# Queries one turn ahead, the last inner block one turn behind, and x in three slots, in a fused cross-attention and ternary feed-forward kernel

### What does this kernel compute?

```python
def attention(query, ctx, mask):                 # query = layernorm(x)
    q, k, v = heads(query @ Wq.T), heads(ctx @ Wk.T), heads(ctx @ Wv.T)
    scores = einsum('bhqd,bhkd->bhqk', q, k) / sqrt(32)
    weights = softmax(where(mask == 0, -1e12, scores))
    return merge(einsum('bhqk,bhkd->bhqd', weights, v)) @ Wo.T

def bitlinear(x, w):
    # x to integers by 127 / max |row|, w to -1, 0, 1 by mean |w|, both scaled back
    return einsum('bsi,oi->bso', act_quant(x), weight_quant(w))

x = x + tanh(g_xattn) * attention(layernorm(x), ctx, mask)
y = layernorm(x)
h = silu(bitlinear(y, w_gate)) * bitlinear(y, w_up)
out = x + tanh(g_ffn) * bitlinear(h, w_down)
```

### Which lines change?

The queries, the row maxima and their copy into q_stack (the new part Q) are taken one turn ahead of the scores that use them, in the turn before. The fourth inner block of the feed-forward ends one turn later: its quantisation, transpose, down product and output are the new part E. All five engines' orders are written anew for this; the last turn has parts H and I for the same pieces, and the first has R. x lies in three slots; the attention's result is written over it, and the buffer x2 is gone. Scores use banks 4 and 5 in turn, queries, maxima and weighted sums 6 and 7, the output projection 4 and 5. High and low values lie side by side in one tensor, so that a batch takes 12 transfers of values in place of 24; the columns that the first matmul of a weighted sum used to clear with stored zeros are cleared by a matmul of its own. Waits follow the new order. Part of the diff:

```diff
 TENSOR_ORDER = """
-    F:gu00 A:q00 F:gu01 A:q10 A:q20 F:gu02 A:s00 F:gu03 A:q30 F:gu10 A:s01 A:s10 A:s11 F:gu11 A:s20 A:s21 F:gu12
-    A:s30 A:s31 F:gu13 A:mT00 F:gu20 F:down00 A:sc00 A:sc01 A:sc02 F:gu21 A:sc03 A:sc04 A:sc10 F:gu22 A:sc11
-    A:pv00 A:sc12 A:pv01 F:gu23 A:sc13 A:pv02 F:gu30 A:pv03 A:sc14 F:down10 A:pv10 F:gu31 A:pv11 F:gu32 A:pv12
-    F:gu33 A:pv13 A:wo00 A:wo10 F:down20 A:wo20 A:wo30 F:down30
+    F:gu00 A:sc00 A:sc01 F:gu01 A:sc02 A:sc03 A:sc04 F:gu02 A:sc10 F:gu03 A:pv00 A:pv01 A:sc11 A:pv02 F:gu10
+    A:sc12 E:down30 A:sc13 A:sc14 A:pv03 F:gu11 F:gu12 A:pv10 A:pv11 F:gu13 F:gu20 A:pv12 A:pv13 A:wo00 A:wo10
+    F:down00 A:wo20 F:gu21 F:gu22 F:gu23 Q:q00 Q:q10 Q:q20 Q:q30 A:wo30 Q:s00 F:gu30 Q:s01 F:down10 Q:s10 Q:s11
+    Q:s20 Q:s21 F:gu31 Q:s30 F:gu32 Q:s31 F:gu33 Q:mT00 F:down20
...
 SYNC_ORDER = """
-    A:qd00 A:qd10 A:qd20 A:qd30 F:tH00 A:qs00 A:qs10 A:m00 F:tH10 A:ta00 A:ta01 A:ta02 A:ta03 N:tx00 A:ta10
-    A:ta11 F:tH20 F:down00 A:ta12 N:tx10 A:ta13 F:tH30 N:tx20 A:tz00 F:down10 N:tx30 A:x00 A:kv00 A:vl00 A:vl10
-    A:vl20 A:tz10 F:down20 A:tz20 A:vl30 A:vl40 F:down30 A:kv10 A:tz30
+    E:tH30 A:ta00 A:ta01 A:x00 A:ta02 A:ta03 A:ta10 A:ta11 F:tH00 N:tx00 A:ta12 N:tx10 N:tx20 N:tx30 E:down30
+    F:down00 A:ta13 Q:qd00 A:tz00 A:vl00 A:vl10 Q:qd10 F:tH10 A:vl20 A:tz10 Q:qd20 Q:qd30 A:vl30 A:vl40 A:kv10
+    Q:qs00 F:tH20 F:down10 Q:kv00 Q:m00 Q:qs10 F:down20 A:tz20 A:tz30
 """
...
+FRONT = "AMNRQW", {"A": 0, "M": 0, "R": 0, "N": 1, "Q": 1, "W": None}
+BACK = "EAFHGI", {"E": NG - 3, "A": NG - 1, "F": NG - 2, "H": NG - 2, "G": NG - 1, "I": NG - 1}
+
+
+def second():
+
+    return "ANQF", {"A": 1, "N": 2, "Q": 2, "F": 0}
+
+
+def middle(g):
+
+    return "ANQFE", {"A": g, "N": g + 1, "Q": g + 1, "F": g - 1, "E": g - 2}
...
-        v_hi = sb("v_hi", [CR, 2, sum(VHW)], f16)
-        v_lo = sb("v_lo", [CR, 2, sum(VLW)], f16)
+        v = sb("v", [CR, 2, V_AT[CH]], f16)
+        v_none = sb("v_none", [CR, (HH - len(SPANS[0])) * HW], f16)
...
-        xbig = sb("xbig", [P, 3 * TT * DM], f32)
-        xs = xbig[:, 0:2 * TT * DM].rearrange("p (u t d) -> p u t d", u=2, t=TT)
-        x2 = xbig[:, 2 * TT * DM:].rearrange("p (t d) -> p t d", t=TT)
+        xbig = sb("xbig", [P, 3 * TT * DM + 32], f32)
+        xs = xbig[:, 0:3 * TT * DM].rearrange("p (u t d) -> p u t d", u=3, t=TT)
...
-        at32 = sb("at32", [P, TT, 2 * P], f32)
+        at32 = sb("at32", [P, 2, 2 * P], f32)
...
             def load_v(b, cc):
                 for i, (h_, key, row, n) in enumerate(SPANS[cc]):
-                    for tile, dram, at, w in ((v_hi, v_hi_dram, VH_AT[cc], HW), (v_lo, v_lo_dram, VL_AT[cc], DH)):
-                        sp.dma_start(tile[row:row + n, :, at + i * w:at + (i + 1) * w],
-                                     dram[key:key + n, b, h_::HH, :]).then_inc(v_in, 16)
+                    sp.dma_start(v[row:row + n, :, V_AT[cc] + i * VW:V_AT[cc] + (i + 1) * VW], v_dram[key:key + n, b, h_::HH, :]).then_inc(v_in, 16)
...
             def q_save(g, cc, _):
+                if g:
+                    sp.wait_ge(q_in[cc // 2], 16 * 3 * g)
                 sp.wait_ge(q_lo_ready, g * KC + (cc + 1))
                 sp.dma_start(q_dram[cc], q_parts[:, cc, :, :]).then_inc(q_saved[cc // 2], 16)
 
             def q_rows(g, hf, _):
                 if g == 0:
                     sp.wait_ge(q_weights, 2)
+                else:
+                    sp.wait_ge(st_mm, (g - 1) * NCH + CH * (hf + 1))
                 sp.wait_ge(q_saved[hf], 16 * 2 * (g + 1))
...
             def load_x(g, _, __):
 
-                if g + 2 < NG:
-                    sp.wait_ge(x2_ready, g * TT + TT)
-                    sp.wait_ge(x_in, 16 * (g + 2))
-                    sp.dma_start(xs[:, g % 2, :, :], x_v[g + 2]).then_inc(x_in, 16)
-
-            pieces = {"A": {"qd": q_save, "qs": q_rows, "m": m_rows, "x": load_x, "tz": z_transposed, "ta": a_transposed, "kv": next_batch, "vl": next_values}, "F": {"down": store, "tH": h_transposed},
+                if 1 <= g < NG - 1:
+                    if g >= 2:
+                        sp.wait_ge(out_ready, (g - 1) * TT + 1)
+                    sp.wait_ge(x_in, 16 * (g + 1))
+                    sp.dma_start(xs[:, (g + 1) % 3, :, :], x_v[g + 1]).then_inc(x_in, 16)
...
             def x_tile(g, t):
-                return xs[:, bass.ds(g % 2, 1), t, :].rearrange("p u d -> p (u d)")
+                return xs[:, g % 3, t, :]
...
             def residual(g, t, _):
                 dve.wait_ge(wo_mm, g * TT + (t + 1))
-                if not first(g):
-                    dve.wait_ge(out_ready, (g - 1) * TT + (t + 2))
-                V.scalar_tensor_tensor(x2[:, t, :], pb[WB[t]][:, :], c(YSC), x_tile(g, t), ALU.mult, ALU.add).then_inc(x2_ready, 1)
+                V.scalar_tensor_tensor(x_tile(g, t), pb[4 + t % 2][:, :], c(YSC), x_tile(g, t), ALU.mult, ALU.add).then_inc(x2_ready, 1)
...
             def scores(g, hf, cc):
                 at = CH * hf + cc
-                if at >= 3:
-                    pe.wait_ge(p_hi_ready, g * NCH + (at - 2))
+                if at >= 2:
+                    pe.wait_ge(p_hi_ready, g * NCH + (at - 1))
                 elif at == 0:
                     pe.wait_ge(k_stack_in, g * 16 + 16)
+                    if not first(g):
+                        pe.wait_ge(x2_ready, g * TT)
                 if cc == 0:
                     pe.wait_ge(q_in[hf], g * (16 * 3) + 16 * 3)
                     pe.wait_ge(m_in[hf], g * 16 + 16)
                 for i, (h_, key, row, n) in enumerate(SPANS[cc]):
                     lo = KLEFT + key_slot(HH * hf + h_) * KSTEP + key - row
-                    ins = T.matmul(pb[5 + at % 3][:, :], k_stack[:, lo:lo + P], q_stack[:, HH * hf + h_, :],
+                    ins = T.matmul(pb[4 + at % 2][:, :], k_stack[:, lo:lo + P], q_stack[:, HH * hf + h_, :],
                                    start=(i == 0), stop=(i == len(SPANS[cc]) - 1))
                 ins.then_inc(st_mm, 1)
 
             def weighted(g, hf, t):
-                if t or hf:
-                    pe.wait_ge(norm_ready, g * (2 * TT) + (TT * hf + t))
+                at = TT * hf + t
+                if at >= 2:
+                    pe.wait_ge(norm_ready, g * (2 * TT) + (at - 1))
                 if t == 0:
                     pe.wait_ge(p_lo_ready, g * NCH + (CH * hf + CH))
-                    if hf == 0:
-                        pe.wait_ge(v_in, g * (16 * 2 * VDMA) + 16 * 2 * VDMA)
+                if at == 0:
+                    pe.wait_ge(v_in, g * (16 * VDMA) + 16 * VDMA)
                 tok = slice(t * P, (t + 1) * P)
+                bank = pb[6 + at % 2]
                 for cc in range(CH):
                     heads = len(SPANS[cc])
                     o = SPANS[cc][0][0] * HW
-                    dst = pb[4][:, o:o + heads * HW]
+                    dst = bank[:, o:o + heads * HW].rearrange("p (h n) -> p h n", n=HW)
+                    both = v[:, hf, V_AT[cc]:V_AT[cc + 1]].rearrange("p (h n) -> p h n", n=VW)
                     hi, lo = (p[0:CR, CH * hf + cc, tok] for p in (p_hi, p_lo))
-                    T.matmul(pb[4][:, o:o + VHW[cc]], hi, v_hi[:, hf, VH_AT[cc]:VH_AT[cc] + VHW[cc]], start=(cc == 0), stop=False)
-                    T.matmul(dst.rearrange("p (h n) -> p h n", n=HW)[:, :, 0:DH], hi,
-                             v_lo[:, hf, VL_AT[cc]:VL_AT[cc] + VLW[cc]].rearrange("p (h d) -> p h d", d=DH), start=False, stop=False)
-                    ins = T.matmul(dst, lo, v_hi[:, hf, VH_AT[cc]:VH_AT[cc] + heads * HW], start=False, stop=(cc == CH - 1))
+                    if cc == 0:
+                        T.matmul(bank[:, heads * HW:HH * HW], hi, v_none[:, :], start=True, stop=False)
+                    T.matmul(dst, hi, both[:, :, 0:HW], start=False, stop=False)
+                    T.matmul(dst[:, :, 0:DH], hi, both[:, :, HW:VW], start=False, stop=False)
+                    ins = T.matmul(dst, lo, both[:, :, 0:HW], start=False, stop=(cc == CH - 1))
                 ins.then_inc(pv_mm, 1)
...
                 at = t * FN + n
-                if at >= 2:
+                if at >= 2 or not first(f):
                     pe.wait_ge(silu_ready, f * (TT * FN) + (at - 1))
                     pe.wait_ge(up_ready, f * (TT * FN) + (at - 1))
-                if n == 1 and t != 1:
-                    pe.wait_ge(out_ready, f * TT + max(t - 1, 0) + 1)
+                if n == 1 and (t or not first(f)):
+                    pe.wait_ge(out_ready, f * TT + t)
...
+            turn(TENSOR_FIRST, *FRONT)
+            turn(TENSOR_ORDER, *second())
+            with pe.Fori(2, NG - 1) as g:
+                turn(TENSOR_ORDER, *middle(g))
+            turn(TENSOR_LAST, *BACK)
```

More of the change, by code:

```diff
@@ L41 @@
 SPANS = [spans(c) for c in range(CH)]
[L42 to L45, removed]
+VW = HW + DH
+V_AT = [VW * sum(len(sp) for sp in SPANS[:c]) for c in range(CH + 1)]
 KLEFT = max(r - k for sp in SPANS for h, k, r, n in sp)
@@ L330, in gated_cross_attention_and_ternary_ffn @@
```

(119 more changed lines are left out.)

203 lines of the change are left out of this document (106 added, 97 removed).

### What does the profiler show before the change?

The page is one execution under the profiler, slowest core; times in us unless marked ns, Lnnn a source line. Parts: engine busy times, 40 slices in busy tenths (PEclk is TensorE's granted clock), DMA queues, the critical chain, the costliest instruction groups (busy, mean ns, idle before and its releaser), DMA issues.

```text
span 1529.2 us, 26538 instructions
## 1 busy us (share of the span) xinstructions
PE 1295.6 (85%) x7296; PEld 614.8 (40%) x7616; DVE 1123.1 (73%) x2577; ACT 986.7 (65%) x1404; POOL 713.6 (47%) x1187
## 2 busy tenths in 40 slices
PE   6556898998889898898979889898978989898896
PEld 3122343444344344444434444444434444443432
DVE  6857688787678788777768877777767777776673
ACT  3674665858476675858467585858558585855764
POOL 2143444545444454545445454645435454542552
PEclk9757999999999999999989999999989999998998
DMA  7873455344464544444454534454463445444222
GB/s 259 240 219 73 96 114 147 76 136 88 121 127 99 147 96 139 89 128 96 118 128 96 147 84 125 103 151 96 114 135 76 129 94 151 96 106 121 49 62 69
DMA packets 392041, 181.41 MB, mean 119 GB/s; under 512 B 329518, under 2 KB 363182, under 8 KB 390472
## 3 DMA queue, kind: packets, MB, share of 16 engines
q1 hardware_dynamic: 392008, 181.04, 47.2%
HBM read 61.64 MB, written 35.46 MB: 63 GB/s over the span
## 4 chain that ended last, share of the span: by engine, by line
issue 24%; DVE 19%; POOL 18%; PE 15%; DMA 10%; ACT 9%; SPq 3%; POOLq 1%; ACTq 0%; DVEq 0%
POOL work L581 5%; DMA q_stack<-mT 5%; PE bank L1154 5%; PE bank L1166 4%; DVE hmx L990 4%; POOL region L590 3%; POOL rs L549 3%; ACT up L723 2%; ACT region L727 2%; DMA aT<-ah 2%; SPq L382 2%; DVE xn L910 2%; DVE region L984 2%; PE bank L1105 2%; DVE ah L947 2%
## 5 line engine op out<-in xcount | busy, mean ns | idle before, releaser
L590 POOL TENSOR_TENSOR region<-region,up 128x512 f32<-128x512 f32 x256 | 324.4, 1276 | 365.4 <-ACT up L723 217.4
L1154 PE MATMUL bank<-tern_gate,region 128*128 128x512 fp8e4 x1024 | 270.3, 387 | 69.5 <-DVE region L984 36.9
L984 DVE SCALAR_TENSOR_TENSOR region<-region,bank 128x512 f32<-128x512 f32 x256 | 172.6, 679 | 160.6 <-ACT region L715 160.6
L1154 PE MATMUL bank<-tern_up,region 128*128 128x512 fp8e4 x1024 | 267.9, 385 | 0.0
L1166 PE MATMUL bank<-tern_down,region 128*128 128x512 fp8e4 x1024 | 236.5, 385 | 13.6 <-DVE o L1008 8.8
L581 POOL TENSOR_TENSOR work<-work 124x512 f16<-124x512 f32 x160 | 190.5, 1198 | 69.4 <-ACT work L684 69.3
L715 ACT ACTIVATE region<-bank,fs 128x512 f32<-128x512 f32 x256 | 176.3, 696 | 48.9 <-PE bank L1154 47.4
L727 ACT ACTIVATE region<-region,fs 128x2048 f32<-128x2048 f32 x64 | 128.2, 2002 | 87.0 <-DVE fs L1001 87.0
L990 DVE TENSOR_REDUCE hmx<-region 128x1 f32<-128x512 f32 x256 | 164.2, 676 | 17.1 <-POOL region L590 17.1
L698 ACT ACTIVATE region<-region,fs 128x512 f32<-128x512 f32 x64 | 46.2, 722 | 195.8 <-DVE fs L977 195.8
L723 ACT ACTIVATE up<-bank 128x512 f32<-128x512 f32 x256 | 152.4, 602 | 26.2 <-POOL region L590 16.8
(11 more groups left out here) (139 smaller groups left out, 2385.3 us busy)
## 6 DMA issues: line engine op xcount, KB each, us to landing
q_stack<-q_rows SPq DMA_DIRECT2D x96, 256.0 KB, 4.9
xbig<-in_x SPq DMA_DIRECT2D x16, 1024.0 KB, 5.7
q_rows<-q SPq DMA_DIRECT2D x64, 256.0 KB, 2.0
out_y<-o SPq DMA_DIRECT2D x64, 256.0 KB, 2.8
q_stack<-mT SPq DMA_DIRECT2D x32, 256.0 KB, 5.3
region<-in_wgT SPq DMA_DIRECT2D x4, 1024.0 KB, 8.3
region<-in_wuT SPq DMA_DIRECT2D x4, 1024.0 KB, 6.9
region<-in_wdT SPq DMA_DIRECT2D x4, 1024.0 KB, 5.0
```

What stands on the lines that cost most here:

```text
L590: nc.gpsimd.tensor_tensor(ht, ht, up[:, n % 2, :], ALU.mult).then_inc(hmul_ready, 1)
L984: V.scalar_tensor_tensor(ht, ht, 1.0, pb[2 * (n % 2)][:, :], ALU.add, ALU.mult).then_inc(silu_ready, 1)
L1154: ins = T.matmul(pb[2 * (n % 2) + w][:, :], xqT[:, k, tok], tern[w][:, k * FF + n * GT:k * FF + (n + 1) * GT], start=(k == 0), stop=(k == ...
```

### How long did it take before?

| | before |
|---|---|
| median of 3 runs | 1533.18 us (1532.57 to 1535.01) |
| profiled execution, its time and its span | 1531.04 us, 1529.2 us |
| granted TensorE clock, mean | 0.959 |
| TensorE (PE) busy | 1295.6 us, 85%, 7296 matmuls |
| VectorE (DVE) busy | 1123.1 us, 73%, 2577 instructions |
| ScalarE (ACT) busy | 986.7 us, 65%, 1404 instructions |
| GpSimd (POOL) busy | 713.6 us, 47%, 1187 instructions |
| chain that ended last: issue, DVE, POOL, PE, DMA, ACT | 24%, 19%, 18%, 15%, 10%, 9% |
| q_stack<-q_rows: issues, median from issue to landing | 96, 4.9 us |
| q_stack<-mT: issues, median from issue to landing | 32, 5.3 us |

### Faster or slower?

The edit saved 6.7% of the run time.

The changed kernel takes 1431.23 us (median of 4 runs, 1429.4 to 1433.55) against 1534.1 us for the kernel before beside it: a ratio of 0.933, with a 95% interval of 0.9311 to 0.9348. I had forecast 1481 us and a range that ended at 1448 us; the gain is twice what I said.

What follows compares the result with a forecast made beforehand. TensorE was taken to bound the middle of the run, with only its waits to win: 20 + 28 + 5 + 7 - 8 = 52 us gained, giving 1481 us, between 1448 and 1522 us, with 0.87 for faster.

Steps and rivals of the forecast that it cites:

- TensorE bounds the middle of the run: Mid-run, TensorE was busy 707.49 of 800 us; about 78 us of matmul a turn stays, so only waits can be won.
- The stop at a change of batch: TensorE's wait on VectorE's product, behind 24 value loads queued before a transpose: 3 x 7.9 us, 20 us won.
- The waits of the query chain: Split maxima, low queries and copied maxima, 3.1 us a turn; taken a turn ahead, 2 us a turn won, 28 us.
- the waits for normalised values and low probabilities: In the attention chain; claimed to stay, though two banks for weighted sums may halve one: 5 us.
- 5 us for the second bank: Two banks for the weighted sums may halve one of the attention chain's waits: 5 us won.
- The charge of 8 us: Given back: scores in two banks instead of three, one more matmul per weighted sum, slot addresses modulo three on VectorE.
- The two ends: Last turn loses 64 query matmuls, 11 us; first turn takes query work on while TensorE has idle time: 7 us net.
- my discount for a busy VectorE in the first turn: VectorE was busy 56.87 of 76 us there, so the last turn's 11 us was counted as 7 us net.
- The strongest way to the other side: Two score banks cost TensorE 4 us in each of 15 turns, VectorE's addressing the rest: 1540 us; slower overall 0.09.

### Why was the prediction wrong?

The main cause of the gain is that two parts of the change work together: the new orders of the engines, and a second PSUM bank for the weighted sums that is taken from the scores. In the two kernels that had one without the other the gain was not there. The numbers, as ratios to the kernel before: that kernel with its scores in two banks and its sums in two, in the old orders, 1.015; the changed kernel with its sums in one bank, 0.999, though it keeps what is won at the changes of batch and in the query chain; with both, 0.933. The reason is in the waits. In the old orders two banks for the scores in place of three make TensorE wait 42.1 us in eleven turns for ScalarE's exponentials. In the new orders, where the queries are ready a turn ahead and the scores of a turn are spread over 19 us in place of 17 us, the same wait is 5.7 us. (Whether the wider spacing or ScalarE's new order does this was not separated.) That frees a bank. The second bank in turn lets the new order put two weighted sums and an output projection back to back; without it TensorE waits 5 us a turn for VectorE's normalisation, and over fourteen turns idles 65.4 us more and is busy 27.3 us longer, at a granted clock of 0.98 in place of 1.00. The test with one bank used the orders made for two, so it shows that they need the second bank, and not what orders made for one bank would reach.

Point by point:

- That TensorE bounds the middle of the run and that only its waits can be won was right. TensorE is busy 77.3 us of a plain turn before and 77.5 us after; the turn fell from 85.7 to 81.7 us.
- The stop at a change of batch, which I put at 20 us for three, was right in size. Turns with it took 92.7, 94.1 and 93.8 us before, 23.5 us over three plain ones; none is over 82.8 us after, so some 21 us are gone. The path was right in its start: in the trace before, a transpose was issued behind fourteen value loads. What waited for a transpose to land was ScalarE (7.65 us), with the copies behind it that empty TensorE's banks, and not a matmul itself. The size came out in part by luck. I took the whole 7.9 us of the stop, three times; of the 23.5 us only 16.8 us are idle time beyond that of a plain turn, and 6.7 us are slower matmuls, as the granted clock fell to 0.50 within the stop and stayed there for some 10 us in the one that took 7.9 us. The slower matmuls I had not counted. Whether fewer transfers or their later place removed the stop was not tried.
- The waits of the query chain (low queries, split maxima, copied maxima), of which I counted 2 us a turn or 28 us as won, were right in size: low queries, split and copied maxima fell from 3.15 to 0.65 us a turn, and the wait for row maxima in fewer banks took 0.65 us back, 1.85 us a turn or 26 us in fourteen.
- The step that failed: that the waits for normalised values and low probabilities "are of the attention chain and stay", with 5 us for the second bank. They were 31.9 us in eleven turns and none is left, 2.9 us a turn or 41 us in fourteen turns. I priced the bank as part of one row of waits in an order that stood still (half of the 16.1 us row would even have been 10 us in fourteen turns), and did not ask what else the orders do with it. In the kernel before, both kinds of wait were for a producer that was late by under a microsecond each time (33 and 22 times). Not all of the 41 us is the bank's: in the changed kernel with its sums in one bank the wait for low probabilities is gone as well, so that part, 20 us in fourteen turns, the new orders remove alone; the wait for normalised values is then 51.1 us in ten turns.
- The charge of 8 us, for two score banks, one more matmul in each sum and slot addresses modulo three, was right in size: the scores' wait for exponentials is 5.7 us in eleven turns, 7 us in fourteen, and the 128 extra matmuls did not lengthen TensorE's busy time, 1290.9 us after against 1295.6 us, at a mean granted clock of 0.973 against 0.959. The third item, addresses modulo three on VectorE, was a misreading: the changed kernel has its VectorE turns written out, so they cost no register work. Writing out the turns of the kernel before changed its time by a ratio of 0.9987.
- The two ends, where the last turn loses its query work (11 us) and the first takes it on, were put at 7 us and brought 14.3 us. Even without my discount for a busy VectorE in the first turn the term would have been 11 us, so some of it has another source, which was not looked for.
- The strongest way to the other side, two score banks that cost 4 us a turn, is real, but in the old orders: in the kernel before with two score banks it was 42.1 us in eleven turns, 3.8 us a turn. In the new ones it is 0.5 us.

Together: 21 + 26 + 41 - 7 = 81 of the 84.8 us of the middle, and 14.3 us at the ends. The 4 us left were not assigned; TensorE's granted clock there went from 0.99 to 1.00.

That the orders' own parts cannot be taken out singly was shown by three more kernels. With the fourth inner block back in its own turn the changed kernel took 1627 us, as TensorE waited 8 us at each seam for the transpose of the last inner rows. With both the queries (which have two banks now) and the inner block back in their own turn it took 1690 us, and with the queries alone back 1806 us, as TensorE waited some 10 and 12 us a turn for VectorE to empty those banks. These orders were made by moving words, so they do not price the places; they show that the banks, slots and loads bring no gain in such orders.

### What carries over to other kernels?

Where several engines each run in a written order, price a change of order and of buffers together: a wait is not a property of its buffer but of how far apart producer and consumer stand in both engines' orders. Many short waits on the bounding engine can go whole when other work is placed between; here 31.9 us of waits under 1 us each did. Add all such rows up before saying that they stay. And when a change takes a buffer from one use for another, ask first whether the new order has made the old use need fewer.

### What did the runs show that I had not expected?

- One PSUM bank was worth 1529.8 - 1431.2 = 98.6 us, over a quarter of it in slower matmuls. Over 400 to 1200 us TensorE's granted clock was 1.00 in the changed kernel (busy 760.62 us), 0.98 with one bank for the sums (719.09 us) and 0.95 with the inner block at home (674.40 us). The sum of the idle time alone does not tell the clock, though. Six plain turns of the kernel before had 8.2 to 8.7 us of idle time each, with no wait over 1.5 us, and ran at 1.00. Nine turns of the kernel with one bank had 8.3 to 9.3 us, with waits of up to 1.8 or 2.6 us, and in seven of them the clock was below 1.00: at the end of the stop that ends at 459.94 us it was at half (1.2 GHz) for some 3 us. The window of that piece:

```profile
459.50:462.50 3.00, 2.56 (x20) 1.72 (x21) 1.53 (x3) 1.55 (x4) 0.85 (x5) 0.50 0.90 205
```

  The output projection comes after this stop, behind one sum: its matmuls of L1070 took 400 ns on average in the kernel with one bank, and 379 ns in the changed kernel. The same stop of 2.64 us in the turn from 861.4 to 948.5 us left the clock at 1.00, so the stop alone does not decide it either.
- VectorE's subtraction for the low halves of the attention's values took 704 ns on average before (L947) and 499 ns after (L978) for the same shape, and 655 ns in the kernel with one bank, which has the new orders too. The long ones lie beside GpSimd's work. Two from the kernel with one bank: first VectorE's rows of its timeline, then GpSimd's.

```profile
895.44 1.21 DVE L978 TENSOR_TENSOR ah<-at,ah 128x256 f16<-128x256 f32 x1
...
899.37 0.39 DVE L978 TENSOR_TENSOR ah<-at,ah 128x256 f16<-128x256 f32 x1
```

```profile
895.10 1.27 POOL L610 TENSOR_TENSOR region<-region,up 128x512 f32<-128x512 f32 x1 [0.60 <-ACT up L750]
899.53 0.29 POOL L566 TENSOR_TENSOR rs<-mv,lnc 128x4 f32<-128x4 f32 x1 [3.16 <-DVE mv L931]
```

The one that began while a GpSimd product ran took 1.21 us and ended after it, the one that began with GpSimd idle 0.39 us. The Trainium skill, SBUF — State Buffer, SBUF: two separate sides, calls the port pair that the two engines share "an exclusive lock, not a bandwidth split", and the traces agree with it: the subtractions of over 0.6 us, 47 before, 18 after and 41 with one bank, of 128 each, all lie beside a GpSimd operation of over 0.6 us, and none of those away from one took over 0.43 us. So when two engines' operations meet also sets how long the work takes: VectorE's busy time fell by 1123.1 - 1082.1 = 41 us with the same 2577 instructions, 25 us of it in this line.
